# AdaLN transformer block on one core: attention output as three fp32r passes, prologue reordered, four PSUM banks for the last group's up-products

## The chip, the cores and the metric

The kernel runs on one core of one Trainium2 chip. The metric is the device time in microseconds (us) of one execution. Engines are named as in the profile: PE is TensorE (PEld its weight loads), DVE is VectorE, ACT is ScalarE, POOL is GpSimd, SP is SyncE.

## What is computed

The input x has shape (8, 1024, 256). Eight rows of conditioning give six vectors each, and the block is linear attention (elu + 1 features, 16 heads of 16) followed by a feed-forward part with a sine term. The reference, cut to what matters:

```python
mod = (silu(c) @ wmod).reshape(8, 6, 1, -1)            # sa, ca, ga, sb, cb, gb
ga = (2 * (ga >= 0) - 1) * maximum(abs(ga), 0.25)      # gb likewise
h = layernorm(x) * (1 + ca) + sa
q, k = elu(h @ Wq + bq) + 1, elu(h @ Wk + bk) + 1      # v = h @ Wv + bv, per head
out = (q @ (k.T @ v)) / (q @ k.sum + 1e-6)
x = x + ga * (out @ Wo + bo)
h = layernorm(x) * (1 + cb) + sb
hidden = h @ W1 + b1                                   # 1024 features
t = hidden + (cos(th) * w_re + sin(th) * w_im) * w_im * sin(th + 0.1 * hidden) * 0.1
x = x + gb * (relu(t) @ W2 + b2)
```

## The kernel before

**Tiling.** A batch has 1024 rows, held as 8 tiles of 128 rows. A group is four tiles, 512 rows; there are 16 groups G = 2b + g (batch b, half g). The 1024 hidden features are 8 chunks f = 0 to 7; c = 8G + f counts chunks over all groups.

**Two number forms.** The large products (projection to q and k, up-product, down-product) run in fp32r: each operand is split into a high part, rounded to fp32r, and a low part, the rest, and `passes` (L1122 to L1126) adds high x high, high x low and low x high, three matmuls per product. Everything else on PE runs in plain fp32, among it the attention output. There, keys and inputs are first summed over the batch (`sum_kv`, L1171), and from that a 256x256 matrix `mg` is made once per batch: `turn_kx`, `spread_ks`, `times_wv`, `mask_kv`, `m_products` (these are with Wo), and `gate_m` (L892), which multiplies by the gate ga. Per group `transpose_q` (L1224) turns the normalised features, ACT copies them from PSUM into `qT` (`copy_qT`, L581), and `attention_out` (L1242) multiplies qT by mg in two pairs of tiles; `add_x` (L913) adds the result to x.

**Loop.** `windows` runs one window per group G, with eight stages f. In each stage PE does `ffn_up` of chunk c (two banks U0 and U1 in turn, so it waits for `add_sine` of chunk c - 2) and `ffn_down` of chunk c - 3 into Y0 and Y1. Beside it, the same window carries the later groups: attention part and second layer norm of group G + 1 (`transpose_q`, `attention_out`, `stats_b`, `apply_b`, `transpose_h`, `h2_high`, `h2_low`), and first layer norm and projection of group G + 4 (`stats_a`, `apply_a`, `transpose_a`, `hT_high`, `hT_low`, `project`, `add_qk_row` which writes zq, `negative_part`, `exps`, `feature_k`, `feature_q`). The last four windows have no group G + 4; there some stages are one later (`late`).

**A chunk's way.** PE `ffn_up` to U; ACT `turns` (L603); DVE `fraction` (L948); ACT `sine` (L609); DVE `add_sine` (L955); POOL `add_bias` (L439); ACT `act_high` (L617); DVE `act_low` (L961, a_lo); PE `ffn_down`.

**Order.** Every engine runs its own list of statements strictly in order; the order inside a window is written out by hand in each engine's `window` as `if f == ...` lines, and semaphores join the engines. Banks Q0 and Q1 are shared by projection, transposes and attention output; `take` makes PE wait for who frees them.

**Prologue.** Statements written out one by one bring groups 0 to 3 through projection and group 0 through attention output and second norm, while weights are split: w1 (L646, L1009), w2 (L672, L1037), wqk. `modulation`, `gates`, `qk_bias`, `ffn_bias` make the constants from c. `keep_busy` issues matmuls on ones.

**End.** After the last window three down-products remain; then `zv` (L1110), the last additions and the output.

## Time and profile before

| | us |
|---|---|
| runs of the kernel, three | 690.53, 688.0, 685.17 |
| median | 688.0 |
| the profiled execution, own time | 685.89 |
| its span, first to last instruction | 683.0 |
| PE busy | 656.8 |
| DVE busy | 563.9 |
| ACT busy | 451.0 |
| POOL busy | 443.0 |
| granted TensorE clock, mean share of full speed | 0.986 |

The span is what the instructions cover; the profiled execution's time is 2.9 us longer. Matmuls overlap in the pipeline and their ends are modelled, so on PE the distance between two starts tells more than a duration.

### The profile page before, as it was taken

The page shows a single profiled execution, that of the slowest core. Times are in us where ns is not written, and L with a number is a line of the kernel's source. Part 1 is how long each engine was busy: PE and PEld are TensorE (multiplying, and loading weights), DVE is VectorE, ACT ScalarE, POOL GpSimd, SP SyncE. Part 2 cuts the span into 40 slices and gives each one's busy share as a digit, 9 for nine tenths or more (in the row PEclk, how much of TensorE's full clock was granted, in tenths as well). Part 3 has the DMA queues.
Part 4 walks back from the last instruction along what each step waited for, and adds up shares of the span by engine and source line. Part 5 has one row for each costly group of instructions (what it writes and reads, how often), then busy time and mean ns, then how long its engine had stood idle before and what let it go on. Part 6 is the DMA issues. An engine that isn't in the chain of part 4 may idle for free.

```text
span 683.0 us, 11156 instructions
## 1 busy us (share of the span) xinstructions
PE 656.8 (96%) x3863; PEld 576.4 (84%) x3863; DVE 563.9 (83%) x1107; ACT 451.0 (66%) x748; POOL 443.0 (65%) x513
## 2 busy tenths in 40 slices
...
DMA packets 12539, 28.33 MB, mean 41 GB/s; under 512 B 1258, under 2 KB 7476, under 8 KB 11588
## 3 DMA queue, kind: packets, MB, share of 16 engines
...
q10 hardware_dynamic: 132, 0.05, 0.0%
...
## 4 chain that ended last, share of the span: by engine, by line
PE 82%; DVE 7%; POOL 4%; ACT 4%; issue 2%; DMA 1%; ACTq 0%; POOLq 0%; DVEq 0%
PE Y L1124 8%; PE Y L1125 8%; PE U L1124 8%; PE Y L1126 8%; PE U L1126 8%; PE U L1125 8%; PE Q L1242 7%; PE KV L1171 4%; PE V L1171 4%; PE Q L1124 4%; PE Q L1125 3%; PE Q L1126 3%; PE Q L1224 2%; PE Q L1254 2%; PE Q L1143 2%
## 5 line engine op out<-in xcount | busy, mean ns | idle before, releaser
L439 POOL TENSOR_SCALAR wk<-wk,cst 128x512 f32<-128x512 f32 x128 | 96.6, 755 | 97.7 <-DVE wk L955 97.7
L1124 PE MATMUL Y<-w_hi,a_hi 128*128 128x256 f32 x512 | 145.6, 284 | 2.6 <-DVE a_lo L961 2.0
L1125 PE MATMUL Y<-w_lo,a_hi 128*128 128x256 f32 x512 | 144.2, 282 | 0.0
L1126 PE MATMUL Y<-w_hi,a_lo 128*128 128x256 f32 x512 | 143.0, 279 | 0.0
L603 ACT ACTIVATE nt<-U,cst 128x512 int32<-128x512 f32 x128 | 87.6, 684 | 77.0 <-PE U L1126 76.7
L609 ACT ACTIVATE wk<-wk,cst 128x512 f32<-128x512 f32 x128 | 92.4, 722 | 38.3 <-DVE wk L948 38.1
L1124 PE MATMUL U<-h_hi,w_hi 128*128 128x512 f32 x256 | 109.2, 427 | 6.4 <-DVE wk L955 3.6
L961 DVE SCALAR_TENSOR_TENSOR a_lo<-wk,a_hi 128x512 fp32r<-128x512 f32 x128 | 112.2, 877 | 2.7 <-ACT a_hi L617 2.7
L948 DVE SCALAR_TENSOR_TENSOR wk<-U,nt 128x512 f32<-128x512 f32 x128 | 87.9, 686 | 29.5 <-ACT nt L603 29.3
L1124 PEld LDWEIGHTS Y<-w_hi,a_hi 128*128 128x128 f32 x512 | 96.2, 188 | 10.9 <-DVE a_lo L961 4.8
L955 DVE SCALAR_TENSOR_TENSOR wk<-wk,gcoef,U 128x512 f32<-128x512 f32 x128 | 93.2, 728 | 10.7 <-ACT wk L609 10.5
L1126 PE MATMUL U<-h_hi,w_lo 128*128 128x512 f32 x256 | 101.3, 396 | 0.0
L1125 PE MATMUL U<-h_lo,w_hi 128*128 128x512 f32 x256 | 100.8, 394 | 0.0
L1125 PEld LDWEIGHTS Y<-w_lo,a_hi 128*128 128x128 f32 x512 | 96.2, 188 | 4.6
L1126 PEld LDWEIGHTS Y<-w_hi,a_lo 128*128 128x128 f32 x512 | 96.6, 189 | 0.0
L617 ACT ACTIVATE a_hi<-wk 128x512 fp32r<-128x512 f32 x128 | 79.8, 623 | 4.0 <-POOL wk L439 2.5
L448 POOL TENSOR_TENSOR xr<-zv,xr 128x256 f32<-128x256 f32 x60 | 42.5, 741 | 28.8 <-DVE zv L972 28.8
L860 DVE TENSOR_TENSOR zq<-Q,qk_b 128x512 f32<-128x512 f32 x64 | 42.4, 680 | 22.5 <-POOL q_ring L403 12.5
L234 POOL TENSOR_TENSOR qp<-q_ring,rno 128x256 f32<-128x256 f32 x60 | 41.8, 728 | 29.2 <-DVE rno L906 29.2
L1124 PEld LDWEIGHTS U<-h_hi,w_hi 128*128 128x128 f32 x256 | 48.4, 189 | 14.1 <-DVE h_lo L941 4.1
L1126 PEld LDWEIGHTS U<-h_hi,w_lo 128*128 128x128 f32 x256 | 48.1, 188 | 11.7
L392 POOL TENSOR_TENSOR kf<-zq,er 128x512 f32<-128x512 f32 x32 | 40.9, 1295 | 24.2 <-ACT er L548 24.2
...
## 6 DMA issues: line engine op xcount, KB each, us to landing
...
```

Source lines behind the costliest of these rows:

```text
L439: gp.tensor_scalar(wk[:, f % 4, :], wk[:, f % 4, :], 1.0, cst[:, c // FC // GPB, FC + f:FC + f + 1], ALU.mult, ALU.add).then_inc(tb_s, 1)
L603: act.activation(turns_i[:, f % 2, :], U[f % 2][:, :], ACT.Identity, scale=0.1 / TURN, bias=cst[:, c // FC // GPB, f:f + 1]).then_inc(y_s, 1)
L609: act.activation(wk[:, f % 4, :], wk[:, f % 4, :], ACT.Sin, scale=SIN_SCALE, bias=cst[:, c // FC // GPB, 2 * FC + f:2 * FC + f + 1]).then_ ...
L617: act.activation(a_hi[:, f % 2, :], wk[:, f % 4, :], ACT.Relu).then_inc(ahi_s, 1)
L948: dve.scalar_tensor_tensor(out=wk[:, f % 4, :], in0=U[f % 2][:, :], scalar=0.1 / TURN, in1=turns_i[:, f % 2, :], op0=ALU.mult, op1=ALU.sub ...
L955: dve.scalar_tensor_tensor(out=wk[:, f % 4, :], in0=wk[:, f % 4, :], scalar=gcoef[:, f:f + 1], in1=U[f % 2][:, :], op0=ALU.mult, op1=ALU.a ...
L961: dve.scalar_tensor_tensor(out=a_lo[:, f % 2, :], in0=wk[:, f % 4, :], scalar=0.0, in1=a_hi[:, f % 2, :].bitcast(F32), op0=ALU.max, op1=AL ...
L1124: pe.matmul(out, a[0], b[0], start=first, stop=False)
L1125: pe.matmul(out, a[0], b[1], start=False, stop=False)
L1126: return pe.matmul(out, a[1], b[0], start=False, stop=last)
L1171: last = pe.matmul(KX[h][:, 0:D + 1], kf[:, t, h * P:(h + 1) * P], xn_of(H)[:, t, 0:D + 1], start=start and t == 0, stop=stop and t == TPG ...
L1242: last = pe.matmul(o[:, t * D:(t + 1) * D], qT[:, k, sl], mg[:, k * D:(k + 1) * D], start=t == 0 and k == 0, stop=t == 1 and k == DC - 1)
```

## The change

It has four parts.

1. The attention output runs as three fp32r passes like the large products. qT becomes qT_hi (written by ACT, as before) and qT_lo (a new DVE subtraction from the bank, `qT_low`); mg becomes mg_hi and mg_lo, made on DVE by `gate_m` in three steps. `attention_out` and the freeing of the Q banks wait for the low half.
2. The prologue's statements have a new order on PE, DVE, ACT and POOL, and the small loads on ACT's queue too. Temporaries are placed in other buffers.
3. Inside the windows some statements change their place.
4. In the last group the up-products use four banks (U0, U1, Q0, Q1), two of the four split halves of the activations lie in hT_hi and hT_lo, and PE's down-products follow a table `DOWNS`.

The pieces below are, in order: the table and two helpers, `gate_m` and `qT_low` on DVE, `attention_out` on PE (two pieces), `ffn_up` on PE, `act_high` on ACT.

```diff
+DOWNS = {0: (), 1: (-3,), 2: (-2,), 3: (-1,), 4: (), 5: (), 6: (0,), 7: (1,), 8: (2, 3, 4, 5, 6, 7)}
+        def u_of(c, f):
+            return (U[0], U[1], Q[0], Q[1])[f % 4] if c >= LAST_C else U[f % 2]
+        def a_of(c, f):
+            if c >= LAST_C and f % 4 >= 2:
+                return hT_hi[:, f % 2, :], hT_lo[:, f % 2, :]
+            return a_hi[:, f % 2, :], a_lo[:, f % 2, :]
...
-                dve.tensor_tensor(mg[:, :].rearrange("p (h n) -> p h n", h=DC),
+                product = kx_all[:, 0:2 * D]
+                dve.tensor_tensor(product.rearrange("p (h n) -> p h n", h=DC),
                                   KV[:, :].rearrange("p (h n) -> p h n", h=DC),
-                                  ga_b[:, :].unsqueeze(1).broadcast_to([P, DC, D]), ALU.mult).then_inc(mg_s, 1)
+                                  ga_b[:, :].unsqueeze(1).broadcast_to([P, DC, D]), ALU.mult).then_inc(mg_pr, 1)
+                dve.wait_ge(mg_pr, 2 * b + 1)
+                dve.tensor_copy(mg_hi[:, :], product).then_inc(mg_pr, 1)
+                dve.wait_ge(mg_pr, 2 * b + 2)
+                dve.tensor_tensor(mg_lo[:, :], product, mg_hi[:, :].bitcast(F32), ALU.subtract).then_inc(mg_s, 1)
+            def qT_low(J, ch, banks=Q):
+                dve.wait_ge(qT_s, 2 * J + ch + 1)
+                dve.tensor_tensor(qT_lo[:, ch, :], banks[ch][:, :], qT_hi[:, ch, :].bitcast(F32),
+                                  ALU.subtract).then_inc(qT_lo_s, 1)
...
-                    pe.wait_ge(qT_s, 2 * J + 2)
+                    pe.wait_ge(qT_lo_s, 2 * J + 2)
...
-                        last = pe.matmul(o[:, t * D:(t + 1) * D], qT[:, k, sl], mg[:, k * D:(k + 1) * D],
-                                         start=t == 0 and k == 0, stop=t == 1 and k == DC - 1)
+                        cols = slice(k * D, (k + 1) * D)
+                        last = passes(o[:, t * D:(t + 1) * D], (qT_hi[:, k, sl], qT_lo[:, k, sl]),
+                                      (mg_hi[:, cols], mg_lo[:, cols]), t == 0 and k == 0, t == 1 and k == DC - 1)
...
-                if c >= 2:
+                if c >= LAST_C + 4:
+                    pe.wait_ge(t_s, c - 3)
+                elif 2 <= c < LAST_C + 2:
                     pe.wait_ge(t_s, c - 1)
...
+                if c >= LAST_C + 4:
+                    act.wait_ge(f2_mm, c - 3)
+                elif c >= LAST_C + 2:
+                    act.wait_ge(qk_mm, TPG * GROUPS)
```

Order inside the windows: PE does `transpose_q` ahead of the stage's down-product (it was behind it) and `times_wv` behind it (it was ahead), and at f = 1 and f = 2 the pairs stand as before except in the late windows, where both `sum_kv` now stand between the two halves of the attention output. In the last window the down-products come by `DOWNS`. DVE does `qT_low` twice at f = 0 behind `act_low`; `mask_kv` at f = 6 behind `act_low` and ahead of the second `add_qk_row` (it was first at f = 7); both `add_x` ahead of the statistics at f = 1; `apply_b` ahead of `ks_rows` at f = 4; `gate_out` at f = 3 in the last group; `hT_low(H, 0)` first at f = 3 instead of last at f = 2. ACT does `copy_kx` at f = 4 (was 2), `copy_ks` behind `turns`, `negative_part(H, 1)` first at f = 7 (was last). POOL does `rstd_b` last at f = 2 (was first at f = 3), and in the last group the residual at f = 5 and 6, two tiles each (was four at f = 2).

The prologue's lists of statements, their middle part (w1_lo and w2_lo stand for the two splitting statements; - is before, + is after):

```text
 DVE
-            add_qk_row(1, 3, 0)
-            apply_a(3, 1, 1)
-            dve.wait_ge(w1_hi_s, 1)
-            w1_lo
-            hT_low(3, 0, 1, U, h_early[1])
-            ffn_bias()
-            add_qk_row(2, 0, 1)
-            hT_low(3, 1, 1, U, h_early[1])
-            add_qk_row(2, 1, 1)
-            ks_rows(0)
-            add_qk_row(2, 2, 1)
-            times_ksum(dve, 0, 0)
-            normaliser(0)
-            add_qk_row(2, 3, 1)
-            over_norm(dve, 0, 0)
-            sine_factors()
-            mask_kv(0)
-            gate_m(0)
-            add_qk_row(3, 0, 1)
-            add_x(0, 0, 0, 0, Y)
-            stats_b(0, 0, 0, 0)
-            normaliser(1)
-            add_x(0, 1, 0, 0, Y)
-            stats_b(0, 1, 0, 0)
-            add_qk_row(3, 1, 1)
-            apply_b(0, 0, 0)
-            w2_lo
-            h2_low(0, 0, 0, U)
-            h2_low(0, 1, 0, U)
-            add_qk_row(3, 2, 1)
+            add_qk_row(1, 3, 0)
+            hT_low(2, 1, 0, U, h_early[0])
+            apply_a(3, 1, 1)
+            hT_low(3, 0, 1, U, h_early[1])
+            add_qk_row(2, 0, 1)
+            add_qk_row(2, 1, 1)
+            w1_lo
+            ks_rows(0)
+            times_ksum(dve, 0, 0)
+            add_qk_row(2, 2, 1)
+            add_qk_row(2, 3, 1)
+            normaliser(0)
+            ffn_bias()
+            hT_low(3, 1, 1, U, h_early[1])
+            over_norm(dve, 0, 0)
+            sine_factors()
+            mask_kv(0)
+            qT_low(0, 0, U)
+            qT_low(0, 1, U)
+            gate_m(0)
+            add_qk_row(3, 0, 1)
+            add_qk_row(3, 1, 1)
+            add_x(0, 0, 0, 0, Y)
+            stats_b(0, 0, 0, 0)
+            add_x(0, 1, 0, 0, Y)
+            stats_b(0, 1, 0, 0)
+            add_qk_row(3, 2, 1)
+            apply_b(0, 0, 0)
+            normaliser(1)
+            h2_low(0, 0, 0, U)
+            h2_low(0, 1, 0, U)
+            w2_lo
 PE
-            project(0, 3), project(1, 0), transpose_a(2), sum_kv(0, 0), project(1, 1), project(1, 2),
-            sum_kv(0, 1), ffn_bias_part(0), ffn_bias_part(1), project(1, 3)
+            project(0, 3), ffn_bias_part(0), transpose_a(2), project(1, 0), project(1, 1), sum_kv(0, 0),
+            project(1, 2), project(1, 3), sum_kv(0, 1), ffn_bias_part(1)
...
-            attention_out(0, 0, 0, Y), project(3, 1), project(3, 2), attention_out(0, 1, 0, Y)
+            project(3, 1), attention_out(0, 0, 0, Y), attention_out(0, 1, 0, Y), project(3, 2)
 ACT
-            exps(0, 0), exps(0, 1), w1_hi, hT_high(2, 0), negative_part(1, 0), table sine of theta, ...
+            hT_high(2, 0), exps(0, 0), exps(0, 1), hT_high(2, 1), negative_part(1, 0) to exps(1, 1),
+            hT_high(3, 0), hT_high(3, 1), w1_hi, table sine of theta, copy_kx(0), ...
```

Before that part, PE issues `keep_busy(14)` first and the transposes of c behind it, and the bias loads bq and bk are issued by ACT behind its first high parts instead of at the start.

## Rows read from the trace of the kernel before

**Rows 1.** The page, busy us by engine

```profile
PE 656.8 (96%) x3863; PEld 576.4 (84%) x3863; DVE 563.9 (83%) x1107; ACT 451.0 (66%) x748; POOL 443.0 (65%) x513
```

**Rows 2.** Stretches: length, PE, PEld, DVE, ACT, POOL busy, PEclk, DMA, GB/s

```profile
0.00:86.88 86.88, 72.97 (x348) 57.28 (x348) 59.41 (x149) 39.91 (x66) 39.69 (x47) 0.92 0.32 109
203.37:241.12 37.75, 37.75 (x225) 33.55 (x224) 33.14 (x65) 27.07 (x46) 27.66 (x33) 1.00 0.11 33
241.12:281.45 40.33, 40.33 (x248) 35.99 (x246) 34.95 (x70) 28.47 (x51) 28.13 (x33) 1.00 0.12 43
647.64:677.63 29.99, 28.06 (x182) 24.60 (x180) 21.89 (x32) 17.37 (x27) 13.42 (x16) 1.00 0.05 18
```

**Rows 3.** Timeline of PE, attention output: start, duration, operation

```profile
208.63 0.28 PE L1124 MATMUL Y<-w_hi,a_hi 128*128 128x256 f32 x1
...
210.05 3.61 PE L1242 MATMUL Q<-mg,qT 128*128 128x256 f32 x16
213.31 0.58 PE L1124 MATMUL U<-h_hi,w_hi 128*128 128x512 f32 x1
213.73 0.39 PE L1125 MATMUL U<-h_lo,w_hi 128*128 128x512 f32 x1
```

**Rows 4.** Groups by form: busy us, mean ns, idle before

```profile
L941 DVE SCALAR_TENSOR_TENSOR h_lo<-Q,cst,h_hi 128x512 fp32r<-128x512 f32 x30 | 22.0, 734 | 0.2 <-ACT h_hi L593 0.2
L913 DVE TENSOR_TENSOR xr<-Q,xr 128x512 f32<-128x512 f32 x30 | 20.2, 672 | 0.2 <-issue 0.2
L892 DVE TENSOR_TENSOR mg<-KV,ga_b 128x512 f32<-128x512 f32 x8 | 5.5, 684 | 1.2 <-PE KV L1210 1.2
L798 DVE TENSOR_SCALAR wk<-wk 8x512 f32<-8x512 f32 x1 | 0.4, 415 | 0.0
```

**Rows 5.** Line 961: ns minimum, median, maximum of one

```profile
L961 DVE SCALAR_TENSOR_TENSOR a_lo<-wk,a_hi x128: 674/805/1789, 101.5 to 675.2; 128x512 fp32r<-128x512 f32 x128
```

**Rows 6.** Timeline of DVE around the attention output, window g = 1

```profile
197.32 0.69 DVE L860 TENSOR_TENSOR zq<-Q,qk_b 128x512 f32<-128x512 f32 x1 [1.19 <-PE Q L1126]
197.93 0.60 DVE L878 SCALAR_TENSOR_TENSOR kvT_ks<-kvT_ks,bvT,KV 128x128 f32<-128x128 f32 x2
198.56 0.43 DVE L883 TENSOR_TENSOR kvT_ks<-kvT_ks,mask 128x256 f32<-128x256 f32 x1
...
207.44 0.69 DVE L961 SCALAR_TENSOR_TENSOR a_lo<-wk,a_hi 128x512 fp32r<-128x512 f32 x1
...
210.12 0.73 DVE L955 SCALAR_TENSOR_TENSOR wk<-wk,gcoef,U 128x512 f32<-128x512 f32 x1
```

**Rows 7.** Timeline of DVE and PE, stages 3 and 4 of that window

```profile
221.14 0.75 DVE L846 SCALAR_TENSOR_TENSOR hT_lo<-Q,cst,hT_hi 128x512 fp32r<-128x512 f32 x1 [1.37 <-ACT hT_hi L535]
...
224.97 1.37 DVE L935 TENSOR_SCALAR xn_b<-xr,mv_b,rs_b 128x256 f32<-128x256 f32 x4
...
226.40 1.10 PE L1254 MATMUL Q<-ident,xn_b 128*128 128x128 f32 x8
```

**Rows 8.** Timeline of PE, the last up-product

```profile
668.81 0.39 PE L1124 MATMUL U<-h_hi,w_hi 128*128 128x512 f32 x1
...
670.19 0.28 PE L1124 MATMUL Y<-w_hi,a_hi 128*128 128x256 f32 x1
```

**Rows 9.** Timeline of the prologue, DVE, ACT and PE

```profile
46.42 0.69 DVE L860 TENSOR_TENSOR zq<-Q,qk_b 128x512 f32<-128x512 f32 x1 [2.23 <-PE Q L1126]
48.32 1.28 ACT L548 ACT_TABLE_LOAD   x1
48.32 2.28 DVE L1009 TENSOR_TENSOR w_lo<-xr,w_hi 128x2048 fp32r<-128x2048 f32 x1
...
70.01 3.43 PE L1242 MATMUL Y<-mg,qT 128*128 128x256 f32 x8 [0.83 <-issue]
...
82.75 2.29 DVE L1037 TENSOR_TENSOR w_lo<-xr,w_hi 128x2048 fp32r<-128x2048 f32 x1
...
86.88 0.47 PE L1124 MATMUL U<-h_hi,w_hi 128*128 128x512 f32 x1 [2.83 <-DVE h_lo L941]
```

311 lines of the change are left out of this document (162 added, 149 removed).

## The prediction

> **What bounds the kernel now.** I read the page's busy times first [rows 1]: TensorE 656.8 of 683.0 us, VectorE 563.9, the others near 450. Then busy time by stretch [rows 2], which the reader should take apart. From 0 to 86.88 us (the prologue, up to the first up-product) TensorE is busy 72.97 us, so 13.9 us stand open there. Two windows of the steady loop, one with g = 1 (37.75 us) and one with g = 0 (40.33 us), have TensorE busy for their whole length: 78.08 us for two groups, and VectorE 33.14 + 34.95 = 68.1 us, with 10.0 us open. The last group's stretch, 647.64 to 677.63, has 28.06 of 29.99. So in the loop a microsecond taken from TensorE is a microsecond of time, as long as VectorE's 10 us per pair are not used up; prologue and tail are chains of waits.
>
> **Attention output, TensorE.** Now 8 fp32 matmuls per group, shown as 16 records; the group runs from 210.05 to the next up-product at 213.31, whose second pass starts 0.42 us later instead of the usual 0.23 [rows 3]. That makes 3.26 + 0.19 = 3.45 us. The new form is 24 fp32r matmuls with 128x256 results, the same form as a down-product, of which 12 take 208.63 to 210.05 = 1.42 us [rows 3]. 24 take 2.84 us. Saved: 0.61 us per group, in 15 windows 9.2 us.
> By the Trainium skill (FP8 and Floating Point Precision, section TensorE Precision Notes) true fp32 is four passes through the array; three in place of four would be a quarter less. By that rule 0.86 us per group would go and 12.9 us in all. The down-product's rows speak against it (0.118 us a pass where a quarter less would need 0.108), so it is a rival with a small chance.
>
> **Attention output, VectorE.** Added: two subtractions per group (qT minus its high part, one operand in PSUM), nearest rows 0.67 us (addition from Q, 128x512) and 0.73 us (h_lo) [rows 4]: I take 0.68, so 2.7 us per pair of windows. Once per pair the gated product mg gets a copy and a subtraction more. The copy lies between 0.42 us (tensor_scalar 8x512 within SBUF) and 0.68 us (the product itself, from PSUM) [rows 4]; I take 0.42. The subtraction has both operands in SBUF: from 0.68 us again to the median 0.81 us of a_lo, whose single instances reach 1.79 us [rows 5]; I take 0.69. Together 3.8 us a pair, at the upper ends 2.9 + 0.68 + 1.79 = 5.4. VectorE then has 71.9 us of work in 78.08 - 1.22 = 76.9 us, 94%. It still fits, if the work falls where VectorE is idle. The Trainium skill (SBUF — State Buffer, section Who interferes with whom) says that a VectorE instruction with two SBUF inputs contends with a GpSimd instruction that reads SBUF, and one with a single SBUF input does not. The spread of a_lo, two SBUF inputs, from 0.67 to 1.79 us [rows 5] agrees with the first half; by it the new qT subtraction stays short and only the gated product's last step can stretch.
>
> **Where it falls.** The attention output now waits for VectorE's low half, where it waited for ScalarE's copy. On VectorE the two subtractions stand behind act_low in stage f = 0, ahead of apply_a, add_sine(0) and all of f = 1. In the g = 1 window a_lo ends at 207.44 + 0.69 = 208.13 [rows 6]; in front of it gate_m grows by 0.42 + 0.69 = 1.11, behind it come 2 x 0.68: the low half is ready at 210.6, and TensorE comes to the attention output at 210.05 [rows 3]. But mask_kv (0.60 + 0.43 us) moves from the head of f = 7 to a place ahead of the add that waits 1.19 us at 197.32 for TensorE [rows 6], so it falls into idle time and everything after is 1.0 us earlier: 209.6, with 0.4 us to spare. In the g = 0 window there is no gate_m and it fits more easily. transpose_q moves ahead of the down-product, which gives the copies 1.42 us more. Behind it, apply_a is 1.4 us later and so is the pre_add that waits for it on GpSimd, and add_sine(0), at 210.12 now [rows 6]: it would end near 212, before the up-product that waits for it (213.31). Later in the window the idle 1.37 us ahead of hT_low at 221.14 takes the rest; past that point it is tight, as apply_b at 224.97 to 226.34 is followed at once by transpose_h at 226.40 [rows 7]. I allow 0.5 us of new waits over the whole loop; bounds 0 and 7 us (below). The other moves inside the windows (copy_kx to f = 4, copy_ks behind turns, negative_part(H,1) ahead of turns(7), rstd_b and hT_low across a stage border) change the order on engines that have a third of their time free, or none at all: nothing, and 0.3 us a window if the cover is gone. In the last windows TensorE waits once or twice for an add_sine behind the normaliser; that chain starts at GpSimd's q products and is not changed, so it stays.
>
> **Last group.** Eight up-products of 1.38 us (668.81 to 670.19 [rows 8], so 0.23 a pass) and eleven down-products of 1.42 need 11.0 + 15.6 = 26.7 us, plus 0.16 for the last to drain; now they take 29.99 [rows 2, 8]. With two banks each up-product waits for the add_sine of two before; four banks let them run ahead. The low half of chunk 7 must be ready when its down-product is due, at about 25.3 us after the group's start. The last up-product starts then at about 15.4 us; behind it at most some 6 us of turns, fraction, sine, add_sine, bias, high and low half: about 23. VectorE has 21.89 us of work here [rows 2]. So the 3.2 us go, I take 3.0; least 1.0, if GpSimd's residual (moved to f = 5 and 6) delays the biases. After the last matmul nothing changes.
>
> **Prologue.** The chain per group is: add rows to zq, ScalarE's exponentials, GpSimd's features, next group's zq. What helps: the add at 46.42 waited 2.23 us for a projection behind sum_kv and bias parts, now in front; the table load of 1.28 us at 48.32, caused by the sine just before, moves to the next group; w1_lo (2.28 us) and the steps of ffn_bias stand before the next zq and now behind it [rows 9]. What costs: ffn_bias_part(0) ahead of transpose_a(2) waits for modulation(1), and the second high part of group 2 stands ahead of the first exponentials, some 1.5 us; behind zq the bias steps now stand ahead of over_norm, and qT_low and the longer gate_m ahead of the attention output. By laying out the new order with these durations I get the first attention output near 72.7 instead of 70.01. From there it is short: pair 1 follows pair 0 at once, where two projections lay between; w2_lo (2.29 us) leaves the path of h2_low. Now 70.01 to 86.88 is 16.9 us; new: 1.5 for the first pair, 3.4 for two adds with statistics (pair 1's matmuls beside the first), 1.4 for rstd_b, 1.4 apply_b, 1.0 transposes, 0.7 high part, 1.9 low halves, the normaliser beside them: 11.3. The first up-product at about 84.0, 2.9 us earlier [rows 9]. The first window passes some of that back, since zq of the last tile and two qT_low stand ahead of its attention output: I take 2.7. Bounds: 6 us gained (under half of the 13.9 us open [rows 2]) and 3 us lost (the later attention output with nothing regained). TensorE's clock is at its lower level, 1.2 of 2.4 GHz, for parts of the prologue (granted 0.92 in the mean [rows 2]); waits at other places may move these stretches, within the same bounds.
>
> **Sum.** 9.2 - 0.5 + 3.0 + 2.7 = 14.4 us. The profiled execution took 685.89 us with a span of 683.0, so 668.6 of span and 671.5. The median of the runs shown is 688.0, 2.1 above it; the same gain gives 673.6, and I forecast 674.
>
> **Rivals.**
> (B) The attention output waits for the low half. At the upper costs the g = 1 window has it at 208.13 + 0.68 + 1.79 + 1.48 - 1.03 = 211.05, 1.0 us late in 7 windows: 7 us lost, gain 9.2 - 7 + 3.0 + 2.7 = 7.9, time 680. For it: a_lo's long instances beside GpSimd. Against: 0.4 us to spare by the medians. Chance 0.11.
> (C) The new prologue loses 3 us instead of gaining: 688 - 9.2 + 0.5 - 3.0 + 3 = 679. For it: two new waits on its early chain; against: three waits that go. 0.11.
> (D) Slower: VectorE becomes the bound. It decides where the stage f = 4 starts (hT_low to apply_b), which has nothing to spare. If of its idle time only the 1.37 us ahead of hT_low can be used, 2.7 us per pair, then 3.8 to 5.4 added us make each of 7.5 pairs 1.1 to 2.7 us longer, TensorE's saving is not collected, and tail and prologue give 5.7: 690 to 702, in the middle 696. For it: apply_b is followed at once by the transposes. Against: it has 10.0 us open per pair [rows 2], most of it in waits for other engines that shrink when VectorE is later. 0.06.
> (E) A quarter of the passes goes: 688 - 12.9 + 0.5 - 5.7 = 670. 0.08.
> That four banks or the reordering do nothing is inside the bounds of A.
>
> **How the numbers follow.** (A) the forecast, 0.64, own range 669 to 679. The range for all: 667 to 684, which leaves out D and the outer edges of the rest. A measurement tells about 1% from no change, 681.1 here. Faster by over 1%: nearly all of A, E, and somewhat over half of B and C: 0.82. Slower by over 1%: half of D, 0.03. Within: 0.15.
>
> **What the profile after would show.** Right: 24 matmuls in the attention output in 2.84 us; two windows in 76.9 us with TensorE busy throughout; VectorE near 72 us in them; the first up-product near 84; the last group in 27 us. Wrong: idle time of TensorE ahead of the attention output with the qT low half as releaser (B), a wait of transpose_h for apply_b in each window (D), a first up-product later than 87 (C), a pass at 0.108 us (E).

## The result, and the profile after

| | before | changed | forecast |
|---|---|---|---|
| time, median, us | 687.65 (4 runs) | 693.37 (692.99 to 695.02, 4 runs) | 674.0 |
| ratio, 95% interval | | 1.0104 (1.0071 to 1.0137) | 0.98 |
| profiled execution, its span | 685.89, 683.0 | 693.21, 691.5 | 671.5, 668.6 |

The change makes the kernel 1% slower; the forecast was 2% faster and its range ended at 684.

Busy time of the changed kernel, one line of the page: TensorE 2.7 us less than in [rows 1], VectorE 40 us more.

```profile
PE 654.1 (95%) x3991; PEld 576.1 (83%) x3991; DVE 603.9 (87%) x1155; ACT 453.1 (66%) x748; POOL 452.2 (65%) x513
```

The same stretches as [rows 2], and three parts of the prologue at TensorE's lower clock (columns: stretch, length, busy us of PE, PEld, DVE, ACT, POOL, granted clock, DMA share, GB/s):

```profile
0.00:97.31 97.31, 76.47 (x356) 60.04 (x356) 67.18 (x153) 40.34 (x67) 39.73 (x49) 0.84 0.28 96
12.00:22.90 10.90, 10.90 (x39) 6.08 (x37) 7.68 (x25) 2.21 (x3) 2.25 (x2) 0.53 0.14 49
73.30:80.10 6.80, 4.23 (x10) 3.17 (x10) 5.69 (x9) 0.00 (x0) 6.24 (x7) 0.50 0.00 0
90.30:97.10 6.80, 4.52 (x15) 3.99 (x16) 6.58 (x8) 3.23 (x6) 4.63 (x6) 0.51 0.00 1
213.97:252.02 38.05, 37.91 (x236) 33.58 (x235) 35.49 (x69) 27.13 (x45) 28.25 (x33) 1.00 0.11 33
252.02:291.59 39.57, 39.57 (x255) 35.71 (x253) 37.30 (x72) 28.99 (x51) 28.83 (x34) 1.00 0.12 44
657.33:686.00 28.67, 27.14 (x182) 24.46 (x180) 22.57 (x33) 17.12 (x27) 14.17 (x17) 1.00 0.05 19
```

The first up-product starts at 97.31 instead of 86.88: 10.4 us lost, where 2.9 were to be gained. The pair of windows takes 77.62 us instead of 78.08 (forecast 76.9); half of the g = 1 windows take 38.6 us instead of the 38.05 shown. The last group takes 28.67 instead of 29.99 (forecast 27).

Where the prologue's time went, VectorE and TensorE between over_norm and the first up-product, timelines of the changed kernel (start, duration, engine, line, operation; in brackets idle time before it and what ended it):

```profile
69.27 1.25 DVE L787 TENSOR_TENSOR th<-th 128x8 f32<-128x8 f32 x1
...
73.01 1.19 DVE L790 SCALAR_TENSOR_TENSOR gcoef<-th 128x8 f32<-128x8 f32 x1
...
74.87 0.95 DVE L903 TENSOR_TENSOR kvT_ks<-kvT_ks,mask 128x256 f32<-128x256 f32 x1
75.74 1.27 DVE L924 TENSOR_TENSOR qT_lo<-U,qT_hi 128x512 fp32r<-128x512 f32 x2
...
78.71 1.12 DVE L917 CAST mg_hi<-kx_all 128x512 fp32r<-128x512 f32 x1
...
87.26 5.17 DVE L966 TENSOR_SCALAR xn_b<-xr,mv_b,rs_b 128x256 f32<-128x256 f32 x4 [0.84 <-POOL rs_b L396]
```

```profile
75.87 2.08 PE L1247 MATMUL KV<-wo_sb,kvT_ks 128*128 128x256 f32 x4 [5.26 <-DVE kvT_ks L903]
80.66 0.36 PE L1161 MATMUL Y<-mg_hi,qT_hi 128*128 128x256 f32 x1 [0.25 <-issue]
...
92.58 1.94 PE L1292 MATMUL U<-ident,xn_b 128*128 128x128 f32 x8 [4.28 <-DVE xn_b L966]
97.31 0.58 PE L1161 MATMUL U<-h_hi,w_hi 128*128 128x512 f32 x1
```

And GpSimd beside them, changed kernel:

```profile
69.20 2.52 POOL L405 TENSOR_TENSOR kf<-zq,er 128x512 f32<-128x512 f32 x2 [12.16 <-ACT er L564]
71.68 2.49 POOL L416 TENSOR_TENSOR q_ring<-zq,er 128x512 f32<-128x512 f32 x2
...
77.05 2.50 POOL L422 TENSOR_TENSOR xr<-xr,go_b 128x512 f32<-128x512 f32 x2
85.93 0.19 POOL L394 TENSOR_SCALAR ve_b<-mv_b 128x4 f32<-128x4 f32 x1 [6.39 <-DVE mv_b L956]
86.21 1.02 POOL L396 TENSOR_TENSOR rs_b<-ve_b,expo 128x4 f32<-128x4 f32 x1
87.20 5.08 POOL L422 TENSOR_TENSOR xr<-xr,go_b 128x512 f32<-128x512 f32 x4
```

The kernel before has the same four operations on 8 elements, in a place where GpSimd is idle (VectorE, kernel before):

```profile
65.39 0.16 DVE L767 TENSOR_TENSOR th<-th 128x8 f32<-128x8 f32 x1
...
65.99 0.17 DVE L770 SCALAR_TENSOR_TENSOR gcoef<-th 128x8 f32<-128x8 f32 x1
```

0.17 us each alone, 1.2 us beside GpSimd's feature_k and feature_q: 4.1 us more for operations nobody had priced. GpSimd's four operations of 1.26 to 1.30 us end at 70.50, 71.72, 72.95 and 74.17, and VectorE's four small ones end 0.02 to 0.03 us behind them: each is done when one operation of GpSimd is. apply_b's four operations take 5.17 us beside the pre_adds, where in the windows they take about 1.4 [rows 7]. Two subtractions that read PSUM (L924) take their 0.64 us each beside GpSimd. The Trainium skill (SBUF — State Buffer, section Who interferes with whom) says that a VectorE instruction with two SBUF inputs, or one in a two-port mode, contends with GpSimd, and one with at most one SBUF input outside such a mode does not. th (two SBUF inputs) and qT_low (one) agree; the slow mg_hi and apply_b, each with one SBUF tensor, would by that rule be in a two-port mode, which no row here shows. The forecast had cited that rule without the two-port mode, and applied it only to the instructions that the change adds; so it kept mg_hi at 0.42 us, where the prologue's took 1.12.

### The profile page after: what moved, and what is told of

Same layout as the page of the kernel before. It is cut to its first block, busy times and chain, and to the rows that moved or that the text cites. A ratio compares the mean times of both kernels' runs of the same rounds, so it can differ in the third digit from the quotient of the medians.

```text
span 691.5 us, 11461 instructions
## 1 busy us (share of the span) xinstructions
PE 654.1 (95%) x3991; PEld 576.1 (83%) x3991; DVE 603.9 (87%) x1155; ACT 453.1 (66%) x748; POOL 452.2 (65%) x513
## 4 chain that ended last, share of the span: by engine, by line
PE 58%; DVE 19%; POOL 15%; issue 5%; ACT 1%; DMA 1%; POOLq 0%; SPq 0%; DVEq 0%; ACTq 0%
PE Y L1161 6%; PE Y L1162 5%; PE Y L1163 5%; PE U L1161 5%; PE U L1163 5%; PE U L1162 5%; POOL qp L241 5%; PE KV L1208 4%; PE V L1208 4%; PE Q L1161 4%; PE Q L1162 4%; POOL q_ring L416 3%; PE Q L1163 3%; POOL xr L422 3%; DVE wk L979 2%
## 5 line engine op out<-in xcount | busy, mean ns | idle before, releaser
L1161 PE MATMUL Y<-w_hi,a_hi 128*128 128x256 f32 x496 | 141.5, 285 | 0.5 <-DVE a_lo L992 0.5
L1162 PE MATMUL Y<-w_lo,a_hi 128*128 128x256 f32 x496 | 139.7, 282 | 0.0
L1163 PE MATMUL Y<-w_hi,a_lo 128*128 128x256 f32 x496 | 138.7, 280 | 0.0
L619 ACT ACTIVATE nt<-U,cst 128x512 int32<-128x512 f32 x124 | 84.7, 683 | 57.6 <-PE U L1163 56.7
L992 DVE SCALAR_TENSOR_TENSOR a_lo<-wk,a_hi 128x512 fp32r<-128x512 f32 x124 | 117.6, 948 | 2.9 <-ACT a_hi L637 2.8
L1161 PE MATMUL U<-h_hi,w_hi 128*128 128x512 f32 x248 | 102.5, 413 | 5.3 <-DVE wk L986 5.3
L979 DVE SCALAR_TENSOR_TENSOR wk<-U,nt 128x512 f32<-128x512 f32 x124 | 85.0, 686 | 16.7 <-ACT nt L619 16.1
L1163 PE MATMUL U<-h_hi,w_lo 128*128 128x512 f32 x248 | 98.2, 396 | 0.0
L986 DVE SCALAR_TENSOR_TENSOR wk<-wk,gcoef,U 128x512 f32<-128x512 f32 x124 | 90.0, 726 | 7.4 <-ACT wk L625 7.1
L557 ACT ACTIVATE er<-zq 128x512 f32<-128x512 f32 x64 | 40.1, 627 | 29.6 <-DVE zq L880 29.4
```

What stands on the lines that cost most here:

```text
L619: act.activation(turns_i[:, f % 2, :], u_of(c, f)[:, :], ACT.Identity, scale=0.1 / TURN, bias=cst[:, c // FC // GPB, f:f + 1]).then_inc(y_ ...
L979: dve.scalar_tensor_tensor(out=wk[:, f % 4, :], in0=u_of(c, f)[:, :], scalar=0.1 / TURN, in1=turns_i[:, f % 2, :], op0=ALU.mult, op1=ALU.s ...
L986: dve.scalar_tensor_tensor(out=wk[:, f % 4, :], in0=wk[:, f % 4, :], scalar=gcoef[:, f:f + 1], in1=u_of(c, f)[:, :], op0=ALU.mult, op1=ALU ...
L992: dve.scalar_tensor_tensor(out=a_of(c, f)[1], in0=wk[:, f % 4, :], scalar=0.0, in1=a_of(c, f)[0].bitcast(F32), op0=ALU.max, op1=ALU.subtra ...
L1161: pe.matmul(out, a[0], b[0], start=first, stop=False)
L1162: pe.matmul(out, a[0], b[1], start=False, stop=False)
```

## The experiments

Each ratio is to the kernel before, run beside it on the same chip; 0.1% is 0.69 us, and the difference of two ratios is uncertain by some 0.3 to 0.55%, that is 2 to 4 us. "First up" and "windows 1-11" (from ScalarE's first turns of window 1 to that of window 12) are from the one profiled execution, whose prologue can differ by several us from another one's of the same kernel: e1's profile has the lower clock from 9 to 36 us and was the slowest of its 11 runs.

| kernel | ratio (95%) | first up | window 1 | windows 1-11 | windows 12-14 | from window 15 |
|---|---|---|---|---|---|---|
| before | 1 | 86.88 | 127.81 | 427.78 | 93.65 | 33.76 |
| changed | 1.0104 (1.0071-1.0137) | 97.31 | 138.01 | 426.78 | 94.12 | 32.59 |
| e1 | 1.0102 (1.0073-1.0131) | 100.65 | 141.29 | 427.57 | 94.15 | 32.59 |
| e2 | 1.0049 (1.0020-1.0079) | 86.48 | 131.65 | 427.01 | 94.16 | 32.58 |
| e3 | 1.0008 (0.9979-1.0038) | 90.96 | 131.64 | 427.05 | 95.71 | 32.60 |
| e4 | 1.0106 (1.0061-1.0150) | 97.78 | 138.40 | 427.53 | 94.30 | 31.87 |
| e8 | 1.0151 (1.0130-1.0173) | 96.84 | 137.49 | 427.39 | 94.19 | 34.33 |
| e10 | 1.0091 (1.0064-1.0118) | 98.94 | 139.58 | 422.87 | 95.66 | 32.59 |
| e12 | 0.9984 (0.9968-1.0000) | 85.10 | 126.64 | 426.41 | 95.69 | 32.56 |
| e15 | 0.9986 (0.9964-1.0007) | 89.37 | 129.40 | 427.49 | 95.82 | 31.99 |
| e16 | 1.0064 (1.0041-1.0087) | 85.78 | 127.95 | 431.43 | 94.46 | 34.36 |
| e17 | 1.0096 (1.0062-1.0130) | 88.97 | 130.25 | 430.06 | 94.40 | 34.29 |

In the profiled executions the changed kernel's span is 8.5 us longer: +10.2 up to window 1, -1.0 in windows 1 to 11, +0.5 in 12 to 14, -1.2 in the rest.

**One statement back, twice.** e1 moves GpSimd's rstd_b(0), e2 VectorE's sine_factors().

```diff
 pre_add(1, 0, 1)          # e1, GpSimd
-rstd_b(0)
 pre_add(2, 1, 0)
 pre_add(3, 1, 1)
+rstd_b(0)
```

> The changed kernel (693.4 us, first up-product at 97.31) with one statement of its prologue moved: on GpSimd, rstd_b(0) goes back behind pre_add(2) and pre_add(3), as it stood before. Theory T1 (the prologue's loss lies in small VectorE operations that now run beside GpSimd's additions): the two pre_adds fall into GpSimd's idle time of 6.39 us at 79.55, apply_b of group 0 goes from 5.17 back to about 1.4 us, the first up-product comes near 93.5, and the time near 689.6 (3.8 less). Rival T2 (the loss comes from the early part: the gates' copies, exps(0) 6.5 us later, TensorE at half clock): the transposes of h wait for something else in the same place and the time stays within 1 us of 693.4.

```diff
 w1_lo                     # e2, VectorE
+sine_factors()
 ks_rows(0)
@@
 over_norm(dve, 0, 0)
-sine_factors()
 mask_kv(0)
```

> The changed kernel with sine_factors() moved on VectorE from behind over_norm to directly behind w1_lo, where GpSimd is idle. T1: its four tiny operations take 0.17 us each instead of 1.2 (4.1 us less), mask_kv(0) ends near 71.7, the first attention product starts near 77, the first up-product near 93.3, the time near 689.4. T2: what follows is set by other work (the projections of group 3, the clock), and less than 1 us comes off. By T1 too a part may stay: the next small operations, mg_hi and apply_b, still meet GpSimd's.

e1 changed nothing (1.0102): apply_b became short, 1.4 us, but the pre_adds in front of it waited 4.52 us for the load of go_b. So the 3.8 us that T1 forecast did not come, and e1 leaves open what the meeting at 87 us alone costs, as it put a wait in its place. e2 gained 0.55%, 3.8 us by the ratios, give or take 3 (2.7 by the medians): the four operations are back at 0.17 us, which fits the term of T1. In its profile the first attention output is 5.6 us earlier, and the first up-product even 10.8, as apply_b too stayed short; but then the pre_adds stretched to 7.01 us beside w2_lo, TensorE waited behind them, and window 1 starts 6.4 us earlier (GpSimd and TensorE of e2):

```profile
83.19 7.01 POOL L422 TENSOR_TENSOR xr<-xr,go_b 128x512 f32<-128x512 f32 x4 [1.53 <-DMA go_b<-full_rows]
```

```profile
92.58 1.97 PE L1261 MATMUL Q<-ident,qp 128*128 128x128 f32 x8 [4.46 <-POOL qp L247]
```

**The whole old order, and the passes undone.** e3 has the prologue lists of before on all four engines. e4 has attention output in plain fp32 in the changed kernel.

```diff
-last = passes(o[...], (qT_hi[...], qT_lo[...]), (mg_hi[...], mg_lo[...]), ...)
+last = pe.matmul(o[...], qT_hi[...], mg_hi[...], ...)     # e4, fp32 buffers
-qT_low(J, 0); qT_low(J, 1)                                # and mg's split
```

> The changed kernel with the statements of all four engines' prologues (and ScalarE's first DMA issues) in the order of before; attention output in three passes, window order and four banks as changed. If the reordered prologue holds the loss (T1 and T2 alike): first up-product near 87 to 88, time about 9 to 10 us under the changed kernel, 683 to 685, which is also under the kernel before by 3 to 5. Rival T3 (the extra VectorE work of the three passes, qT_low and mg_hi and mg_lo, costs the prologue its 10 us): the first up-product stays beyond 92 and the time beyond 688.

> The changed kernel with attention output in plain fp32 again (no qT_low, no split of mg); prologue, window order and banks as changed. T1 and T2: the three passes are worth 0.6 us a group at most on TensorE, of which the windows showed 0.2 to 0.3; the prologue gets back mg_hi and mg_lo and one qT_low (some 3 us); net within 2 us of 693.4. T3 (the conversions are the cost): 5 us or more under 693.4. A rival that holds the forecast's sum (0.61 us saved in each of 15 windows): about 698, some 5 us slower than the changed kernel.

e3: the prologue order holds 6.6 us of the loss, give or take 3 (1.0104 to 1.0008). But e3 is level with the kernel before, not 3 to 5 us under it: passes, windows and banks together bring nothing visible. Its prologue also shows what the passes cost there: mg_lo takes 1.63 us beside GpSimd, and TensorE idles 3.22 us ahead of the attention output, where gate_m now has three steps, instead of 0.83 [rows 9]. e4: within 0.02% of the changed kernel, give or take 0.55%, as T1 and T2 said.

**GpSimd's list.** e5 puts all of GpSimd's prologue back, e6 adds e2, e7 adds normaliser(0) ahead of two add_qk_rows and ffn_bias behind mask_kv; e9 is e7 with GpSimd's list as changed. e8 takes the four banks away.

```diff
+pre_add(1, 0, 1)          # e5, GpSimd; rstd_b(0) as in e1, post_add(0) ahead of q_scale(1)
 feature_k(2)
 feature_q(2, 1, 0)
 q_times_ksum(1, 0, 1)
-pre_add(1, 0, 1)
@@
+normaliser(0)             # e7 and e9, VectorE, behind times_ksum
 add_qk_row(2, 2, 1)
 add_qk_row(2, 3, 1)
-normaliser(0)
-ffn_bias()
 hT_low(3, 1, 1, ...)
 over_norm(dve, 0, 0)
 mask_kv(0)
+ffn_bias()
@@
-return (U[0], U[1], Q[0], Q[1])[f % 4] if c >= LAST_C else U[f % 2]
+return U[f % 2]           # e8; down-products, residual and gate_out as before
```

> The changed kernel with GpSimd's prologue alone in the order of before: pre_add(1) ahead of feature_k(2), and rstd_b(0) behind pre_add(2) and pre_add(3). e1_rstd_b_behind showed that the two pre_adds were held by the load of go_b (4.52 us), which waits for pre_add(1) to have read the batch before; so theory T1 now names two causes in one statement list: pre_add(1) late, so go_b late, so pre_add(2) beside apply_b. With both put back, pre_add(2) starts near 77 right behind q_times_ksum, without a wait for go_b, apply_b(0) takes 1.4 us instead of 5.17, and the time is 689 to 690. T2 (the early part and the clock): it stays within 1 us of 693.4.

> e5_pool_order_before and e2_sine_early together: both places where tiny VectorE operations ran beside GpSimd are mended. T1: the gains add, 3.8 for apply_b and 2.7 for the sine factors (the median of e2_sine_early was 2.7 under the changed kernel), so about 687, level with the kernel before. If one of them had already covered the other (rival: both only fill the same wait of the first up-product), it stays at 689 to 691.

> e6_pool_and_sine with VectorE's chain to the first transpose_q in front: normaliser(0) directly behind times_ksum, ahead of add_qk_row(2,2) and (2,3) as before, and ffn_bias behind mask_kv(0). If the over_norm that ends 3.9 us later than before is on the path (T1's third part), another 1.5 to 2.5 us come off: near 685. If project(3,0) or GpSimd's feature_k(2), later by one or two additions, sets the pace there, it stays within 1 us of e6.

> The changed kernel without the four banks of the last group: up-products alternate between U0 and U1, down-products trail by three, gate_out(14) in slice 2 and the residual in one piece, as before. If the four banks gave the 3.0 us of the forecast, the last window (first up-product to the end of the span, 34.2 us) becomes 37 us and the time 696.4. By the profile of the changed kernel, which shows 1.2 us less than before in the last group, 694.6. The prologue is untouched, so the difference is read from the start of window 15 to the end.

> The changed kernel with the two edits on VectorE's early list together (sine_factors behind w1_lo; normaliser(0) directly behind times_ksum, ffn_bias behind mask_kv), GpSimd's list left as changed. e5 and e6 showed that GpSimd's old list costs time in the new prologue, because go_b is loaded only after gate_m(0): e6 was 4.1 above e2, and e7 was 2.4 under e6. So theory T4 (the path to the first up-product runs over_norm, transpose_q, mask, m_products, gate_m, attention output, rstd_b, apply_b; every us in it counts once) expects 690.7 - 2.4 = 688.3. Rival (the scatter of TensorE's half clock between runs is as large as the edit): nothing beyond e2, 690 to 691.

e5: 1.0166 (1.0142 to 1.0191), 4 us worse than the changed kernel. Its profile does not show these 4 us, as window 1 starts at 138.17 us there and at 138.01 in the changed kernel; it shows what took the meeting's place. GpSimd in e5:

```profile
85.08 4.99 POOL L422 TENSOR_TENSOR xr<-xr,go_b 128x512 f32<-128x512 f32 x4 [6.28 <-DMA go_b<-full_rows]
90.16 0.19 POOL L394 TENSOR_SCALAR ve_b<-mv_b 128x4 f32<-128x4 f32 x1
```

pre_add(1) was done at 62 us, and go_b still came only at 85: on the sync engine's queue the load of go_b for batch 1 stands behind the wait for gate_m(0). So my expectation's reason (the load waits for pre_add(1)) was wrong. Besides, the early pre_add(1) meets VectorE's w1_lo (3.20 us instead of 2.28, the addition 3.33 instead of 1.30), a new meeting that the changed kernel doesn't have. The changed kernel with the load of go_b moved ahead was not run. e6: 1.0143 (1.0120 to 1.0166); e7: 1.0081 (1.0053 to 1.0110), so the old normaliser order is worth 0.6% there, give or take 0.4, but e9 came to 1.0073 (1.0053 to 1.0092) where 688.3 was expected, no better than e2: single moves did not add up. e8: the last window's stretch is 34.33 us without the banks and 32.59 with them, 1.7 us; by the ratios, 3.2 us, give or take 2.7.

**The loop without the added VectorE work.** e10 leaves the two qT_low operations out of every window; the low part of qT is then not that of the group, and the Q banks come free with ScalarE's copy. The three steps of gate_m stay.

```diff
-if f == late and do_b:    # e10, VectorE, windows
-    qT_low(J, 0)
@@
-if f == late and do_b:
-    qT_low(J, 1)
@@
-pe.wait_ge(qT_lo_s, 2 * J + 2)
+pe.wait_ge(qT_lo_s, 2)
+pe.wait_ge(qT_s, 2 * J + 2)
```

> The changed kernel, with the two qT_low operations of every window left out (the low half of qT stays that of group 0, so the attention output of the other groups lacks its own low part); all 24 matmuls of attention output stay. If VectorE's added work is what ate the saving in the g = 1 windows (a_lo, kf and xn_b late by 0.1 to 0.3 us each): their length falls from 38.05 and 38.6 to about 37.5, the g = 0 windows stay at 39.35, and the time falls by 3 to 6 us, to 688 to 690. If TensorE's own time sets the windows (rival), they stay as they are and the time within 1 us of 693.4.

The g = 1 windows are 37.67 us, all six within 0.04, where the changed kernel has 38.05 or 38.6; g = 0 windows stay at 39.36; windows 1 to 11 are 3.9 us shorter. A pair is 77.03, nearly the 76.9 of the forecast. So TensorE's saving is there, and VectorE's added work takes it back. The whole time fell by 0.13% only, less than expected and less than its error: its profile has the prologue 1.6 us and windows 12 to 14 1.5 us longer. That is not explained.

What it displaces, changed kernel: a g = 1 window of 38.05 us (GpSimd, then VectorE), and one of 38.61 us, with its two waits of TensorE (GpSimd, VectorE, TensorE):

```profile
222.11 2.55 POOL L422 TENSOR_TENSOR xr<-xr,go_b 128x512 f32<-128x512 f32 x2 [2.02 <-DVE xn_a L860]
...
225.74 2.52 POOL L405 TENSOR_TENSOR kf<-zq,er 128x512 f32<-128x512 f32 x2
```

```profile
219.45 1.28 DVE L924 TENSOR_TENSOR qT_lo<-Q,qT_hi 128x512 fp32r<-128x512 f32 x2
...
223.38 1.83 DVE L992 SCALAR_TENSOR_TENSOR a_lo<-wk,a_hi 128x512 fp32r<-128x512 f32 x1
```

```profile
144.17 3.10 POOL L422 TENSOR_TENSOR xr<-xr,go_b 128x512 f32<-128x512 f32 x2 [2.02 <-DVE xn_a L860]
```

```profile
145.43 0.68 DVE L992 SCALAR_TENSOR_TENSOR a_lo<-wk,a_hi 128x512 fp32r<-128x512 f32 x1
```

```profile
149.25 0.70 PE L1208 MATMUL KV<-xn_a,kf 128*128 128x257 f32 x2 [0.25 <-POOL kf L405]
159.76 1.09 PE L1292 MATMUL Q<-ident,xn_b 128*128 128x128 f32 x8 [0.27 <-DVE xn_b L966]
```

qT_low stands ahead of apply_a, so apply_a comes later, and with it GpSimd's pre_add, which starts 6.14 us behind the window's start instead of 5.34 in e10, and feature_k (kf) behind it, 9.77 instead of 8.97. TensorE's sum_kv waits for kf: 0.39 us lost in every g = 1 window. In all of them act_low (two SBUF inputs) and the second addition of pre_add start within 0.02 us of each other. In three of the six act_low is the one that stretches, to 1.83 us, which costs TensorE nothing: the down-product at 225.37 follows the up-product without a gap. In the other three the addition stretches, to 1.85 us (the 3.10 above), kf is 0.13 us later still, the transposes of h wait for apply_b, and 0.95 us is lost. These are the 38.6 us windows. The same split is in all 90 g = 1 windows (1 to 11) of the 15 kernels that do qT_low in the windows and have pre_add in its old place: the longer windows are those in which the addition stretches.

The split of mg has a price too, ahead of the attention output (TensorE, changed kernel):

```profile
219.22 0.39 PE L1163 MATMUL U<-h_hi,w_lo 128*128 128x512 f32 x1
219.59 0.38 PE L1161 MATMUL Y<-w_hi,a_hi 128*128 128x256 f32 x1
219.81 0.28 PE L1162 MATMUL Y<-w_lo,a_hi 128*128 128x256 f32 x1
```

gate_m's two new steps push act_low back; it ends at 219.53, and the down-product's first two passes lose 0.13 and 0.10 us. e10 has this too, and e4, where mg is not split, has not.

**Which part of the prologue.** e11 is e3 with the changed order from m_products(0) on: pair 1 of attention output directly behind pair 0, project(3,1) in front of both, w2_lo behind h2_low (the diff shows the main pieces). e12 adds one exchange on the sync engine. e13 and e14 are e12 with the lines of the change's diff in the start alone (up to transpose_a(3), apply_a(3) and exps(1)) and in the middle alone (from there to m_products(0) and mask_kv(0)).

```diff
 m_products(0)             # e11 on e3, TensorE
-attention_out(0, 0, 0, Y)
 project(3, 1, ...)
-project(3, 2, ...)
+attention_out(0, 0, 0, Y)
 attention_out(0, 1, 0, Y)
+project(3, 2, ...)
@@
 apply_b(0, 0, 0)          # e11 on e3, VectorE
-w2_lo
+normaliser(1)
 h2_low(0, 0, 0, U)
 h2_low(0, 1, 0, U)
+w2_lo
@@
-sp.wait_ge(mg_s, 1)       # e12, sync engine
-load_ga(1)
 sp.wait_ge(pre_s, 4)
 load_go(1)
+sp.wait_ge(mg_s, 1)
+load_ga(1)
```

> e3_old_prologue (before's prologue in all engines, 687.6) with the changed kernel's order from m_products(0) on (TensorE: project(3,1) ahead of attention output and its two halves back to back; VectorE: from gate_m(0) on, with w2_lo behind h2_low; ScalarE: both h2_high ahead of negative_part(3,*)). In e3 the profile shows TensorE idle for 3.22 us ahead of attention output, 6.8 us at half clock behind it, and w2_lo (2.3 us) ahead of h2_low. If the late half of the new order is the good half: first up-product near 87 instead of 90.96, time 683 to 685, under both kernels. If the late half holds the loss: first up-product beyond 93, time beyond 690.

> e11_late_half_new with one exchange on the sync engine's queue: the load of go_b for batch 1 ahead of the wait for gate_m(0) and the load of ga_b. go_b then lands near 62 instead of 4 us behind gate_m(0), pre_add(2) starts as soon as q_times_ksum(1) ends (about 76.6), and rstd_b(0), which stands behind the two pre_adds, 1 us or so earlier: 0.5 to 1.5 us under e11. Rival: rstd_b(0) waits for the statistics of attention output anyway, no difference beyond 0.5 us.

> e12_gate_row_early (683.8) with the changed kernel's order in the first stretch of the prologue alone, on TensorE up to transpose_a(3), on VectorE up to apply_a(3), on ScalarE up to the first operation on kx (w1_hi behind exps(1), bq and bk issued late). In the changed kernel exps(0) starts 6.5 us later than before, but zq(2,0) comes only 0.2 us later. Theory T5 (the start's delay is regained by transpose_a(3), the loss lies in the stretch from there to m_products): within 1.5 us of e12, 683 to 685.5. Theory T2 (the start holds the loss): 4 us or more over e12, 688 or more.

> The complement: e12_gate_row_early with the changed kernel's order in the middle stretch alone, from transpose_a(3), apply_a(3) and copy_kx(0) to m_products(0) (w1_lo behind two add_qk_rows, normaliser(0) behind two more, ffn_bias and hT_low(3,1) ahead of over_norm, sine_factors so beside GpSimd's feature_k(2)). T5: over_norm ends 3 us later, the four sine factors take 1.2 us instead of 0.17, first up-product near 91, time 689 to 691. T2: within 1.5 us of e12. If both e13 and e14 stay within 2 us of e12, the two halves of the loss need each other.

e11: 1.0001 (0.9982 to 1.0021), first up-product 87.59 instead of e3's 90.96. The late part of the new order gains 3.0 us in the profiles up to window 1, but 0.5 by the ratios, which is within the noise. e12: 0.9984, 1.2 us under e11, within the noise too. e13: 1.0075 (1.0049 to 1.0101); e14: 1.0065 (1.0039 to 1.0090). Against e12 the two parts cost 6.2 and 5.6 us by the ratios, where together, in the changed kernel, they cost 7 (1.0104 against e11's 1.0001). So these are not the prices of the two parts in the changed kernel, and the traces say why. In e13 exps(0) starts at 40.5 instead of 32.9, the ks row at 65.1 instead of 57.2; but much of that is a wait that the mixture makes, the new start having w1_hi late and the old middle w1_lo early (VectorE of e13):

```profile
57.94 3.30 DVE L1040 TENSOR_TENSOR w_lo<-xr,w_hi 128x2048 fp32r<-128x2048 f32 x1 [5.18 <-ACT w_hi L676]
```

In the changed kernel exps(0) starts 6.5 us later than in the kernel before, and yet zq(2,0) comes at 56.02 instead of 55.81 and the ks row at 60.08 instead of 58.25: there the start costs 1.8 us, so that T5 (the start's delay is regained) fits it better than T2 (the start holds the loss), which e13's 4 us and more seemed to bear out. Both e13 and e14 also have pre_add(1) early, on GpSimd, where it meets w1_lo (3.30 and 3.22 us instead of 2.28); the changed kernel has it late. In e14 exps(0) starts at 32.9 as in e12, and over_norm, pushed behind two add_qk_rows, ffn_bias and hT_low, starts 5.4 us later and meets feature_k (VectorE, then GpSimd, of e14):

```profile
68.41 5.16 DVE L247 TENSOR_TENSOR qp<-q_ring,rno 128x256 f32<-128x256 f32 x4
73.49 0.15 DVE L787 TENSOR_TENSOR th<-th 128x8 f32<-128x8 f32 x1
```

```profile
67.78 2.70 POOL L405 TENSOR_TENSOR kf<-zq,er 128x512 f32<-128x512 f32 x2 [7.57 <-ACT er L564]
70.44 2.84 POOL L416 TENSOR_TENSOR q_ring<-zq,er 128x512 f32<-128x512 f32 x2
```

5.16 us instead of 1.42 [the same four operations of e12 at 63.02]. Here the sine factors escape (0.17 us): with the meeting in over_norm's place, the price is nearly the same, 3.7 us for 4.1. It is a hole of GpSimd, 57.3 to 65.4 us in e12, into which this VectorE chain fits in the old order and not in the new one.

**What the passes and the windows are worth.** e15 is e12 with native attention output, e16 is e12 with the old order in the windows and so without the banks, e17 the passes alone on the kernel before, with its own orders.

```diff
 gate_out(G - 1, before[0])   # e16 and e17, VectorE, windows as before
+if f == late and do_b:
+    qT_low(J, 0)
+    qT_low(J, 1)
```

> e12_gate_row_early with attention output in plain fp32 (no qT_low, no split of mg). This prices edit 1 by itself in a good prologue. By the traces the three passes save 0.57 us a group on TensorE (8.5 over the kernel), of which the g = 1 windows gave back all and the g = 0 windows nothing, so 3.5 to 4 us stay, while the prologue pays 1 to 2 us for mg_lo and qT_low: 685.5 to 687. By the forecast's sum: 9.2 more, 693. If the conversions cost what they save: 683 to 684.5.

> e12_gate_row_early with the windows' statements in the order of before on all engines (and so without the four banks), qT_low behind act_low in the slice of transpose_q. The banks are worth 1.7 us in the last window by e8's trace. If the windows' new order carries weight for the three passes (it puts transpose_q ahead of the down-product, so that qT_low is done before attention output): the old order adds 0.3 us or more to each window, time 690 or more. If it doesn't matter: 685 to 686.

> Edit 1 alone: the kernel before with attention output in three passes (qT_low behind act_low in transpose_q's slice, mg split), its own prologue order, its own windows, no four banks. By the forecast's term for edit 1 this is 9.2 us under before, 677 to 678. By the runs so far: the windows of e16 (old order with the passes) took 3.6 us more than before over windows 1 to 11, and the prologue of e3 4 us more, so 690 to 695.

e15: level with e12 (0.9986 and 0.9984). e17: 0.96% slower than before, 6.6 us, where the forecast's term was 9.2 us gained: windows 1 to 11 take 2.3 us more, and window 1 starts 2.4 us later. e16 against e12: the new order of the windows carries 5.0 us in windows 1 to 11 (431.43 and 426.41); with native attention output the new order does nothing (e4 and before: 427.53 and 427.78). So the new order is what the passes need, and no gain of its own.

**One more try.** e18 moves the pre_add of the windows on GpSimd.

```diff
-if f == 1 and do_a:
+if f == 4 and do_a:
     pre_add(H, b + LEAD, g)
```

> e12_gate_row_early with GpSimd's pre_add of a window moved from slice 1 to slice 4, where the trace of e12 shows GpSimd idle for 3.25 us. In the g = 1 windows it ran beside act_low (1.83 us instead of 0.68) and ahead of feature_k, for which sum_kv waits. If that is what holds the g = 1 windows at 38.05 to 38.6 instead of the 37.67 that e10 showed: they come to 37.7 to 37.9, 0.2 to 0.8 us less for each of 6, and the time is 681 to 682.5, under every kernel so far. If apply_b or hT_low now meets the moved addition instead (the same rule in another place): no gain, or 1 us slower than e12.

0.9959 (0.9937 to 0.9982): the only kernel whose interval lies below 1, 2.8 us. But its median, 683.7, is that of e12, and the windows didn't shorten: those with g = 1 take 38.6 to 39.1 us instead of 38.1 to 38.6, those with g = 0 39.0 instead of 39.36, and the sum over windows 1 to 11 is 1.4 us more. The wait of sum_kv for kf is gone, as it should be. But act_low of the g = 0 windows now meets feature_k (VectorE and GpSimd of e18):

```profile
250.24 1.83 DVE L992 SCALAR_TENSOR_TENSOR a_lo<-wk,a_hi 128x512 fp32r<-128x512 f32 x1
```

```profile
250.23 3.00 POOL L405 TENSOR_TENSOR kf<-zq,er 128x512 f32<-128x512 f32 x2
```

In the g = 1 windows the moved pre_add pushes feature_q back, the add to zq waits for it, and h2_low behind that is 1.1 us later than in e12, so that TensorE waits 0.22 us for it (VectorE, then TensorE, of e18; e12 has 1.35 us for the first wait and none for the second):

```profile
232.85 0.69 DVE L880 TENSOR_TENSOR zq<-Q,qk_b 128x512 f32<-128x512 f32 x1 [2.01 <-POOL q_ring L416]
```

```profile
234.25 0.50 PE L1161 MATMUL Q<-wqk_hi,hT_hi 128*128 128x512 f32 x1 [0.22 <-DVE h_lo L972]
```

So the rival of its expectation held in its number, no gain, though by these ways and not by those it named. The difference to e12's ratio, 0.25%, is within its error.

## Why the prediction was wrong

- **Attention output on TensorE** (3.45 to 2.84 us, 0.61 saved): right. The 24 matmuls run from 221.11 to 223.97, 2.86 us, and the next up-product's second pass starts 0.23 us behind its first, where it was 0.42: 0.59 saved, and 0.56 by the g = 0 windows without and with the passes (39.92 us in e4, 39.36). Rival E did not come: a pass is 0.119 us, not 0.108, so three passes save a sixth, and not the quarter that follows from the four passes that the Trainium skill states for true fp32 (FP8 and Floating Point Precision, section TensorE Precision Notes).
- **"I allow 0.5 us of new waits over the whole loop"**: failed, by size. Of the 11 x 0.56 = 6.2 us that the passes save in windows 1 to 11, the changed kernel keeps 0.75 against e4 and 1.0 against the kernel before. e10 puts the waits that qT_low makes at 3.9 us (426.78 and 422.87): six g = 1 windows, three with 0.39 us and three with 0.95. Of the 1.5 us left, act_low behind the longer gate_m explains 1.4 (six times 0.23). The first attention output was not late, so the 0.4 us to spare held, and in the windows mg_hi and mg_lo took 0.43 and 0.69 us, as priced. The sums of work were right too, 35.49 + 37.30 = 72.8 us for 71.9. What failed is the path: the forecast saw that "apply_a is 1.4 us later and so is the pre_add that waits for it on GpSimd", and stopped there. Behind pre_add stands feature_k, and TensorE's sum_kv waits for that. Rivals B and D named late waits, D even the transposes waiting for apply_b, but neither the size nor the way.
- **"The other moves inside the windows ... nothing"**: wrong with the passes: 5.0 us (e16 against e12, which also lacks the banks, but these are outside windows 1 to 11); right without them (e4).
- **Last group** (3.0, at least 1.0): 1.2 us in the profiles, 1.7 by e8. Its act_low at 657.44 took 1.83 us beside GpSimd, so that the second add_sine ended at 659.92, and the up-product waited for it (TensorE, changed kernel). The forecast had taken no such wait:

```profile
659.98 0.50 PE L1161 MATMUL U<-h_hi,w_hi 128*128 128x512 f32 x1 [1.11 <-DVE wk L986]
```

- **Prologue** ("laying out the new order with these durations", -2.7, bounds -6 to +3): the step that failed most, +10.2 us up to window 1. The start of each step in both kernels:

| step | before | changed | later by | new in this step |
|---|---|---|---|---|
| ks row | 58.25 | 60.08 | 1.8 | 1.8 |
| normaliser(0) | 61.55 | 64.72 | 3.2 | 1.3, two adds to zq ahead of it |
| over_norm | 64.05 | 67.93 | 3.9 | 0.7, ffn_bias and hT_low |
| mask_kv, behind the sine factors | 66.19 | 74.23 | 8.0 | 4.2, sine factors |
| gate_m | 69.21 | 77.98 | 8.8 | 0.7, qT_low among it |
| attention output | 70.01 | 80.66 | 10.7 | 1.9, mg_hi and mg_lo |
| rstd_b's second step | 80.40 | 86.21 | 5.8 | 4.8 regained |
| end of apply_b | 82.83 | 92.43 | 9.6 | 3.8, apply_b |
| first up-product | 86.88 | 97.31 | 10.4 | 0.8 |

The forecast had the attention output 2.7 us later and 11.3 us from there to the first up-product; they were 10.7 and 16.7. The start cost 1.8 us up to the ks row, near the "some 1.5 us" of the forecast, and the late part regained 4.8. What failed is "with these durations": they came from rows where the moved operations had other neighbours. The sine factors, mg_hi and apply_b take 2.6 to 7 times as long beside GpSimd, 4.1, 0.7 and 3.8 us more, together 8.6 of the 13.3 us between the forecast's first up-product and the measured one (84.0 and 97.31); the other 4.7 are waits and queueing that the table spreads over its steps. By the whole times, e3 shows that the order holds 6.6 us of the loss, and e2 that the sine factors' place holds 3.8 of them, each give or take 3. For apply_b's 3.8 us no run shows a price of its own, as in e1 and e5 a wait of 4.52 and 6.28 us for the load of go_b, behind gate_m(0), took its place; the forecast had not looked at that load. Rival C had the place and a third of the size.
- **The clock**: TensorE runs at its lower level for 31 us of the changed prologue (11.9 to 22.1, 35.8 to 42.6, 73.3 to 80.2, 90.4 to 97.2), for 17 before (12.3 to 19.1, 32.8 to 36.2, 70.3 to 73.8, 87.4 to 90.8). The last two stretches begin within the waits of 5.26 and 4.28 us shown above, which began at 70.6 and 88.3. With TensorE's work of 4.23 and 4.52 us in them at half speed, at most 4.4 us of the 10.2 hang on these two, and at most 3.4 us more on the first two, 17 us long where they were 10. The loss does not need it: in e14 window 1 starts 6.7 us later than in e12, and both have 13.6 us at the lower level before it. e13 has 34 us, so its loss may hold a share of the clock.

Open: why e10's and e9's whole times are above what their windows and moves give, the 4 us of e5 that its profile does not show, and the 2 us more of windows 12 to 14 in e3, e10, e12 and e15.
